# Expert rows weighted and scattered with addition into token sums, in place of a gather of both rows at the end

## The diff under test

The two weights of a token are stored in DRAM behind its row (`token_table` now has 258 columns), so that a gather brings them along. `token_parts` picks the right one of the two for each slot row, and `result` multiplies the row by it. In place of the scatter to `expert_rows`, GpSimd scatters with addition into `token_sums`, which was preset with the residual `BR` during the routing. Adds of one unit wait for those of the unit before it; in the mixed units the second add waits for the first one too. The final loads and the `final` step are gone: four copies from DRAM to DRAM move `token_sums` to the output. `gather_x` also waits until the weights of the buffer's former contents have been read. Rows of unfilled slots all go to the same 128 spare rows behind the sums.

```diff
-    xn_dram = nc.dram_tensor("token_table", (NPAD, D), F32, kind="Internal").ap()
-    y_dram = nc.dram_tensor("expert_rows", (DUMP + SC * P, D), F32, kind="Internal").ap()
+    xn_dram = nc.dram_tensor("token_table", (NPAD, ROW), F32, kind="Internal").ap()
+    acc_dram = nc.dram_tensor("token_sums", (NPAD + P, D), F32, kind="Internal").ap()
...
+            sp.dma_start(acc_dram[0:NPAD, :].rearrange("(t p) d -> p t d", p=P), BR).then_inc(s_acc, 16)
+            sp.wait_ge(s_msum, 1)
+            sp.dma_start(xn_dram[:, D:D + 2].rearrange("(t p) k -> p t k", p=P),
+                         route[:, 0:2 * NT].rearrange("p (t k) -> p t k", k=2)).then_inc(s_w_st, 16)
             for i in range(4):
                 sp.wait_ge(s_sc[i], 16 * NB)
...
-            for g in range(3):
-                load_y(g, g)
-            for g in range(NT // 4):
-                store_out(g)
...
+            for i in range(4):
+                sp.dma_start(out[i * (N // 4):(i + 1) * (N // 4) if i < 3 else N, :],
+                             acc_dram[i * (N // 4):(i + 1) * (N // 4) if i < 3 else N, :]).then_inc(s_out, 16)
+            sp.wait_ge(s_out, 64)
...
                 if not first:
                     pool.wait_ge(s_xgT, n - 1)
+                    pool.wait_ge(s_tw, n - 1)
...
                 for h in range(2):
                     j = 2 * i + h
                     pool.wait_ge(s_yr, n * 2 + h + 1)
+                    if h and isinstance(n, int) and n >= PURE:
+                        pool.wait_ge(s_sc[j - 1], b * 16 + 16)
+                    if not h:
+                        for q in range(2):
+                            if i:
+                                pool.wait_ge(s_sc[q], b * 16 + 16)
+                            elif not (isinstance(b, int) and b == 0):
+                                pool.wait_ge(s_sc[2 + q], b * 16)
                     pool.sem_inc(s_hold, 1)
-                    pool.indirect_dma_start(out=y_dram[:, :],
+                    pool.indirect_dma_start(out=acc_dram[:, :],
                                             out_offset=bass.IndirectOffsetOnAxis(ap=si[:, j:j + 1], axis=0),
-                                            in_=Y[j], in_offset=None).then_inc(s_sc[j], 16)
+                                            in_=Y[j], in_offset=None, oob_is_err=True, compute_op=ALU.add).then_inc(s_sc[j], 16)
...
+                for h in range(2):
+                    j = 2 * i + h
+                    dve.wait_ge(s_y0, n * 2 + (h + 1))
+                    dve.tensor_scalar(Y[j], Y[j], tw[:, ds(n * 2 + h, 1)], None, ALU.mult).then_inc(s_yr, 1)
...
                 dve.tensor_copy(XT16[i][:, 0, :, :], XF).then_inc(s_xt, 1)
+                dve.tensor_tensor(parts[:, 0, :], XGw[i][:, :, 0:1].rearrange("p h a -> p (h a)"), front[:, ds(n * 2, 2)], ALU.mult)
+                dve.tensor_tensor(parts[:, 1, :], XGw[i][:, :, 1:2].rearrange("p h a -> p (h a)"), second[:, ds(n * 2, 2)], ALU.mult
+                                  ).then_inc(s_tp, 1)
                 dve.wait_ge(s_xt, n * 2 + 1)
                 dve.tensor_tensor(XT16[i][:, 1, :, :], XF, XT16[i][:, 0, :, :], ALU.subtract).then_inc(s_xt, 1)
+                dve.wait_ge(s_tp, n + 1)
+                dve.tensor_tensor(tw[:, ds(n * 2, 2)], parts[:, 0, :], parts[:, 1, :], ALU.add).then_inc(s_tw, 1)
...
-            def final(t, y, rows):
-                o = BR[0:rows, ds(t, 1), :].rearrange("p a d -> p (a d)")
-                dve.scalar_tensor_tensor(out=o, in0=y[0:rows, 0, :], scalar=wts[0:rows, 0, ds(t, 1)], in1=o,
-                                         op0=ALU.mult, op1=ALU.add).then_inc(s_fin0, 1)
```

More of the change, by code:

```diff
@@ L58, in build_gnn_moe @@
     EDGE_ROWS = ((0, FULL // 16 * 16), (FULL // 16 * 16, FULL))
-    DUMP = 2 * NPAD
+    ROW = D + 2
+    PITCH = D + 8
     EW = E * KD * H
@@ L229, in build_gnn_moe @@
         lt16 = A[:, 22 * 256 + 64:22 * 256 + 64 + 2 * NT].bitcast(F16).rearrange("p (v t) -> p v t", v=2)
-        wts = route[:, 0:2 * NT].rearrange("p (k t) -> p k t", k=2)
+        wts = route[:, 0:2 * NT].rearrange("p (t k) -> p k t", k=2)
         gidx = route[:, 2 * NT:2 * NT + SC].bitcast(I32)
@@ L241, in build_gnn_moe @@
         HLO = A[:, 4096:5120].bitcast(F16)
-        XGr = [RS[:, i, :] for i in range(4)]
+        XGr = [R[:, i * PITCH:i * PITCH + ROW] for i in range(4)]
+        XGw = [R[:, 2 * i * PITCH:2 * (i + 1) * PITCH].rearrange("p (h d) -> p h d", h=2)[:, :, D:D + 2] for i in range(2)]
+        tw = A[:, 5760:5760 + SC]
+        second = A[:, 5760 + SC:5760 + 2 * SC]
+        front = A[:, 5760 + 2 * SC:5760 + 3 * SC]
+        parts = A[:, 5760 + 3 * SC:5760 + 3 * SC + 4].rearrange("p (k h) -> p k h", k=2)
         XF = A[:, 5120:5120 + KD * SLOT_ROWS].rearrange("p (k t) -> p k t", k=KD)
-        Y = [RS[:, 4 + i, :] for i in range(4)]
-        FIN = [A[:, 2048 * i:2048 * (i + 1)].rearrange("p (t k d) -> p t k d", t=4, k=2) for i in range(3)]
+        Y = [RS[:, 5 + i, :] for i in range(4)]
         def ps(name, shape, dt=F32):
@@ L315, in build_gnn_moe @@
             sem(n) for n in ("gcopy", "xgT", "xf", "xt", "h1", "gelu", "hs", "y", "yr"))
-        s_yload = [sem(f"yload{i}") for i in range(3)]
-        s_fin0, s_fin, s_out = sem("fin0"), sem("fin"), sem("out")
+        s_w_st, s_acc, s_y0, s_tw, s_tp, s_out = (sem(n) for n in ("w_st", "acc", "y0", "tw", "tp", "out"))
         block = ctx.enter_context(nc.Block())
@@ L484, in store_token @@
                 sp.wait_ge(s_v, t + 1)
-                sp.dma_start(xn_dram[ds(t * P, P), :], V[i]).then_inc(s_xh_st[i], 16)
+                sp.dma_start(xn_dram[ds(t * P, P), 0:D], V[i]).then_inc(s_xh_st[i], 16)
             with sp.Fori(0, NT // 4) as g:
@@ L578, in _ @@
             slot_id = A[:, 21 * 256 + 64:21 * 256 + 64 + SC]
-            pool.iota(slot_id, pattern=[[P, SC]], base=DUMP, channel_multiplier=1,
+            pool.iota(slot_id, pattern=[[0, SC]], base=NPAD, channel_multiplier=1,
                       allow_small_or_imprecise_dtypes=True).then_inc(s_tri, 1)
@@ L609, in gather_x, with add_y @@
                                             ).then_inc(s_xg[j], 16)
-            def scatter_y(n, b, i, count, first):
+            def add_y(n, b, i, count, first):
                 if not first:
@@ L630, in turn @@
                         gather_x(n + 3, 1 - i, n * 2 + 4, False)
-                        scatter_y(n, b, i, n * 2 + 5, first)
+                        add_y(n, b, i, n * 2 + 5, first)
                     else:
-                        scatter_y(n, b, i, n + ST + 1, first)
+                        add_y(n, b, i, n + ST + 1, first)
+            pool.wait_ge(s_w_st, 16)
             for n in range(3):
                 gather_x(n, n % 2, n + 1, n < 2)
+            pool.wait_ge(s_acc, 16)
             turn(0, True, U)
-            with pool.Fori(1, NB - 2) as b:
+            with pool.Fori(1, PURE // U) as b:
+                turn(b, False, U)
+            for b in range(PURE // U, NB - 2):
                 turn(b, False, U)
@@ L1754, in _ @@
             link(dve.tensor_copy(vi, vh.bitcast(I32)))
[L1755 to L1759, removed]
+            dve.tensor_copy(second, vi)
+            dve.tensor_scalar(front, vi, -1.0, 1.0, ALU.mult, ALU.add)
+            link(dve.tensor_tensor(tok, tok, slot_id, ALU.subtract))
+            link(dve.tensor_tensor(tok, tok, filled, ALU.mult))
+            link(dve.tensor_tensor(tok, tok, slot_id, ALU.add))
+            dve.tensor_copy(sidx, tok).then_inc(s_routed, 1)
             dve.wait_ge(s_b2, 16)
@@ L1774, in result @@
                                              in1=b2bc[:, ds(e, 1), :].rearrange("p a d -> p (a d)"),
-                                             op0=ALU.mult, op1=ALU.add).then_inc(s_yr, 1)
+                                             op0=ALU.mult, op1=ALU.add).then_inc(s_y0, 1)
+                for h in range(2):
+                    j = 2 * i + h
+                    dve.wait_ge(s_y0, n * 2 + (h + 1))
+                    dve.tensor_scalar(Y[j], Y[j], tw[:, ds(n * 2 + h, 1)], None, ALU.mult).then_inc(s_yr, 1)
             def split(n, es, half, first):
```

## The computation

```python
x = x + gnn(layernorm(x), edges)                  # graph layer
xt = layernorm(x)
probs = softmax(xt @ Wr + br)
top_p, top_idx = top_k(probs, 2)
weights = top_p / top_p.sum(-1)                   # two weights of a token
xn = normalise(xt)
xe = xn * ln_g[e] + ln_b[e]
h = gelu(xe @ W1[e] + b1[e])                      # 256 -> 1024
y = h @ W2[e] + b2[e]                             # 1024 -> 256
out = x + sum(weights[k] * y[top_idx[k]] for k in 0, 1)
```

## Baseline

| | before |
|---|---|
| median of the runs | 837.64 us |
| profiled execution, own time | 835.0 us |
| its span in the profile | 833.3 us |
| PE busy | 663.1 us (80%) |
| DVE busy | 546.2 us (66%) |
| POOL (GpSimd) busy | 340.3 us (41%) |
| software DMA queue (gathers and scatters) | 13056 packets, 35.67 MB |
| hardware DMA queue q1 | 47542 packets, 76.82 MB |
| first token gather issued | 466.4 us |
| last scatter issued | 795.9 us |

### Profiler output for the unedited kernel

The page is one execution under the profiler, slowest core; times in us unless marked ns, Lnnn a source line. Parts: engine busy times, 40 slices in busy tenths (PEclk is TensorE's granted clock), DMA queues, the critical chain, the costliest instruction groups (busy, mean ns, idle before and its releaser), DMA issues.

```text
span 833.3 us, 19453 instructions
## 1 busy us (share of the span) xinstructions
PE 663.1 (80%) x6328; PEld 554.7 (67%) x6329; DVE 546.2 (66%) x1526; ACT 380.2 (46%) x756; POOL 340.3 (41%) x377
## 2 busy tenths in 40 slices
PE   4587998999899975664922399999999999999900
PEld 4466687887788762323911279889999999998800
DVE  7887888789888836984379155555555555554446
ACT  0685666654555434782310044444444444455400
POOL 1000777777777752500008414444444444343110
PEclk9999999999999986955555599999999999999965
DMA  8978555564777786316300101111111111111067
GB/s 279 375 243 270 176 170 177 155 188 145 255 245 254 239 323 204 154 52 244 115 1 0 38 14 52 52 50 49 45 44 50 47 47 44 52 52 40 16 226 260
DMA packets 60831, 113.43 MB, mean 136 GB/s; under 512 B 6835, under 2 KB 39895, under 8 KB 60378
## 3 DMA queue, kind: packets, MB, share of 16 engines
q1 hardware_dynamic: 47542, 76.82, 27.1%
q0 software_dynamic: 13056, 35.67, 13.2%
q10 hardware_dynamic: 164, 0.05, 0.0%
HBM read 87.02 MB, written 25.50 MB: 135 GB/s over the span
## 4 chain that ended last, share of the span: by engine, by line
PE 43%; POOL 23%; DVE 14%; issue 8%; DMA 7%; ACT 3%; SPq 1%; DVEq 0%; ACTq 0%; POOLq 0%
POOL WALL L547 20%; PE ph L1116 18%; PE pa L1133 9%; PE ph L1133 8%; POOL R L591 2%; DMA WALL<-message_table,route 2%; PE pb L1070 2%; DMA A<-expert_rows 2%; PE px L1102 2%; PE pa L910 1%; PE pa L1064 1%; DVE B L1585 1%; DMA WALL<-in_L_gnn_gcn_W 1%; DMA token_table<-R 1%; DVE R L1588 1%
## 5 line engine op out<-in xcount | busy, mean ns | idle before, releaser
L547 POOL DMA_INDIRECT WALL<-message_table,route x160 | 173.5, 1084 | 129.1 <-DMA message_table<-WALL 80.7
L840 ACT ACTIVATE A<-ph,params,small 128x256 f32<-128x256 f32 (+1 forms) x256 | 122.1, 535 | 166.3 <-PE ph L1116 166.3
L1116 PE MATMUL ph<-A,WALL 128*128 128x256 f16 (+1 forms) x1536 | 189.3, 262 | 5.2 <-DVE A L1800 4.5
L1116 PEld LDWEIGHTS ph<-A,WALL 128*128 x1536 | 139.9, 98 | 23.7 <-issue 6.4
L970 PE MATMUL ph<-WALL 128*128 128x160 f16 x1600 | 150.1, 234 | 2.7 <-ACT WALL L700 2.6
L970 PEld LDWEIGHTS ph<-WALL 128*128 128x128 f16 x1600 | 118.5, 98 | 34.5 <-ACT WALL L700 4.2
L1787 DVE TENSOR_SCALAR A<-A,small 128x1024 f16<-128x1024 f32 (+1 forms) x64 | 43.2, 686 | 148.4 <-ACT A L840 148.4
L621 POOL DMA_INDIRECT expert_rows<-R,route x56 | 55.3, 987 | 169.1 <-DVE R L1773 160.1
L700 ACT ACTIVATE WALL<-pa 128x500 f16<-128x500 f32 x128 | 75.2, 588 | 92.8 <-PE pa L942 92.0
L1133 PE MATMUL pa<-WALL,A 128*128 x672 | 91.8, 273 | 0.0
L1382 DVE TENSOR_SCALAR R<-WALL 128x500 f16<-128x500 f16 x256 | 91.6, 358 | 0.0
(11 more groups left out here) (314 smaller groups left out, 891.5 us busy)
## 6 DMA issues: line engine op xcount, KB each, us to landing
WALL<-in_L_ffn_W SPq DMA_DIRECT2D x16, 1024.0 KB, 10.9
S<-in_L_ffn_W SPq DMA_DIRECT2D x32, 512.0 KB
w_parts<-WALL SPq DMA_DIRECT2D x16, 512.0 KB
WALL<-w_parts SPq DMA_DIRECT2D x2, 4096.0 KB, 14.4
WALL<-in_x SPq DMA_DIRECT2D x8, 768.0 KB, 7.8
A<-expert_rows SPq DMA_DIRECT2D x6, 1024.0 KB, 7.8
message_table<-WALL SPq DMA_DIRECT2D x5, 640.0 KB, 8.7
token_table<-R SPq DMA_DIRECT2D x25, 128.0 KB, 1.7
```

The costliest lines, as they stand in the source:

```text
L547: pool.indirect_dma_start(out=GS[:, r, :], out_offset=None, in_=t_dram[:, :], in_offset=bass.IndirectOffsetOnAxis(ap=src_g[:, u * ROWS_G + ...
L840: last = act.activation(HF[:, c * SLOT_ROWS + h * w:c * SLOT_ROWS + (h + 1) * w], UP[:, c % 4, h * w:(h + 1) * w], ACT.Gelu, bias=params[: ...
L1116: last = pe.matmul(UP[:, c % 4, h * rows:(h + 1) * rows], w[:, ds(e, 1), k, c * P:(c + 1) * P].rearrange("p a h -> p (a h)"), XT16[i][:, v ...
```

## On the chip

New time over old: 1.021, so slower.

The kernel became slower: 854.6 us median (four runs, 851.58 to 856.51) against 836.99 us before, a ratio of 1.021 (95% interval 1.0172 to 1.0247). The time before is here the median of four runs; the 837.64 us ahead of the prediction are the median of the first three of them.

What follows compares the result with a forecast made beforehand. TensorE was taken to set the loop's pace, so the loop keeps its time; only the end moves, gaining about 14 us from 837.64 us, hence 824 us, range 813 to 847 us.

Steps and rivals of the forecast that it cites:

- The loop keeps its time: Expert loop: TensorE sets the pace at about 10.9 us a unit; DVE's 1.90 us and GpSimd's 4.89 us waits cover the additions.
- A scatter lands in 2.42 us, and the adds lie a unit apart: Expert loop: waits order the adds of neighbouring units, but with this spacing and landing time the loop should keep its time.
- The DVE's additions come to under 1.5 us: Expert loop, per unit: two weight multiplications and three tiny operations on the DVE, under 1.5 us, covered by the gaps.
- Residual and weights are stored before the first gather: Routing stage: the residual store and 3200 eight-byte weight pairs run while DMA engines idle, both over before the first gather.
- The end, a gain of 14 us: After the loop: last adds until about 805 us, 3.2 MB copy 8 to 11 us, end about 819 to 820, before 833.3.
- The way to the other side, few DMA engines for the copy: Final copy: on two DMA engines it would take some 30 us, the kernel about 846 us; slower had chance 0.21.

## Looking back

### Why the prediction was wrong

The main cause, outright: the loop over the experts became 29.6 us longer, because GpSimd issues the gather of the token rows behind the adds of an earlier unit, and the adds and the weighting lengthened that chain by about 3 us where it had 1.1 us to spare. With nothing but the gather moved ahead of the adds, the changed kernel took 826.4 us in place of 854.6 us, and the loop exactly as long as before the change.

- **The loop keeps its time, since the gaps of the DVE and GpSimd cover the additions.** This is the step that failed. The forecast read the DVE's 1.90 us and GpSimd's 4.89 us of idle time as spare. But GpSimd's gap lies ahead of the result. Behind the result stands a chain, two scatters (1.3 us apart), an index copy, two gathers and a landing of 3.0 us, whose end TensorE needs for the next transposes. Before the change the rows landed 1.1 us before TensorE loaded for them: second gather at 570.00 us, landed at 573.0 us, transposes at 574.25 us. From result to second gather the chain took 6.0 us before and 9.0 us after the change. TensorE stood idle for 12 of 150 us, where it had been busy throughout. With the two additions to the chain, the adding form of the scatter and the multiplication with the weights, taken out of the changed kernel singly and together, the 24 units of loop, 265.7 us before and 295.3 us after, took 279.1 us with plain scatters, 286.0 us without the weighting and 267.0 us with neither.
- **A scatter lands in 2.42 us, and the adds lie a unit apart, so their order costs nothing.** True of the waits between adds in the pure units: with the gather ahead the same waits were there and TensorE had no stall. What counted was another property of the add, which the forecast put at nothing: it holds GpSimd for 1.6 us where the plain scatter holds it for 1.0 us, twice per unit.
- **The DVE's additions come to under 1.5 us, and the gaps cover them.** The size was right: the two multiplications take 0.60 us and the three tiny operations 0.15 us each. That they are covered was not: the weighting put 0.65 to 0.9 us into the chain. In the kernel before alone, such a second multiplication by ones made it 10 us slower (846.9 us), though 1.1 us seemed to spare. The delay shifted GpSimd's index copy and first gather onto the DVE's splits into float16 parts, and each took 0.3 us longer there.
- **Residual and weights are stored before the first gather.** Right. Their stores were issued at 417.3 and 431.7 us and had landed at 429.8 and 437.4 us; the first gather was issued at 469.9 us, after a wait for the routing.
- **The end, a gain of 14 us.** The mechanism was right, the size slightly off: 11.6 us. The last four adds follow one another every 4.6 us, not the estimated 3.2 us; an add landed 3.9 us after its start, where a plain scatter took 2.4 us. With plain scatters under the same waits the step was 3.3 us. So, counted from the transposes of the last unit, the last add landed 11.5 us later than the last scatter before, not 7 us. The copies and the end took 11.9 us where about 14 us were expected, in place of 35.0 us before.
- **The way to the other side, few DMA engines for the copy,** did not come true: the 3.2 MB moved at 283 to 375 GB/s, with a DMA share of 0.76 to 1.07 of sixteen engines. The forecast's own terms for this way, the last add at 805 us and then 30, 2 and 2.3 us, give about 844 us with the 4.3 us between span and measured time, not 846 us. The kernel did end slower, by 7.6 us more than the 847 us of the range, but for a reason that the forecast doesn't name; that it gave slower a chance of 0.21 is no foresight of it.

### What to carry to other kernels

Idle time of an engine is spare only if what it issues afterwards has time to spare as well. For an engine that issues loads for a ring of buffers, follow each load to its use and note how long before it lands: here a single microsecond stood between a loop bound by TensorE and one bound by GpSimd's order of work. Then ask over how many units the chain closes: here it closed over two, so 0.8 us less in it gave back 9.3 us over 24 units, half of what a count per unit gives. Where an in-order queue has to wait for a result, put the loads that don't depend on it ahead of that wait: issuing each gather one place earlier turned this change from 2% slower into 1.2% faster.

### What the runs showed of the hardware

An indirect DMA that adds 128 rows of 1 KB in DRAM holds GpSimd for 1.55 to 2.4 us, most often 1.6 us, and lands 3.9 us after its start in the median. The plain scatter of the kernel before holds GpSimd for 0.97 to 1.0 us and lands after 2.4 us.

Short GpSimd work can take several times as long beside the DVE. In the changed kernel an index copy was held until a DVE operation with two inputs ended, as the timeline shows:

```profile
564.95 1.77 POOL L623 DMA_INDIRECT token_sums<-R,route  x1 [0.30 <-issue]
...
565.88 0.75 DVE L1799 TENSOR_SCALAR A<-A,small 128x1024 f16<-128x1024 f32 x1 [3.61 <-ACT A L846]
565.96 2.02 POOL L595 COPY route<-route 128x2 int32 x1
566.67 1.28 DVE L1803 SCALAR_TENSOR_TENSOR A<-A,small 128x1024 f16<-128x1024 f32 x1
```

The copy ends at 567.98 us, the DVE's operation at 567.95 us. The first 0.76 us of the copy's 2.02 us lie beside the scatter ahead of it, which ends at 566.72 us; behind that the copy took 1.26 us, where an undisturbed one takes 0.2 us. The Trainium skill's page "SBUF — State Buffer", section "Who interferes with whom", says that GpSimd shares a pair of SBUF ports with the DVE, taken for a whole instruction: a DVE instruction with two SBUF inputs blocks a GpSimd one that reads SBUF. This trace agrees, with 1.26 us for the copy.

Not every meeting costs: the gather at 568.69 us before the change ran 1.00 us though such an operation of the DVE began 0.06 us after it. With plain scatters and no weighting, a gather that began 0.16 us after one took 1.99 us:

```profile
583.37 1.28 DVE L1799 SCALAR_TENSOR_TENSOR A<-A,small 128x1024 f16<-128x1024 f32 x1
583.53 1.99 POOL L600 DMA_INDIRECT R<-token_table,route  x1 [0.86 <-POOL route L595]
```

This fits the page's rule that the order of issue decides who blocks, as far as GpSimd goes; the DVE's operation took 1.28 us both times and was not seen to wait for the gather. The 0.4 us by which the index copy and the 0.3 us by which the gathers grew in the chain after the change are probably such meetings. In the changed kernel without the weighting the copy took 1.26 us behind the scatter in 8 of the 9 units of over 12.2 us between 505 and 738 us, and 0.2 us in most of the short ones. No run measured the meetings by themselves.
